# Attention step of a fused block: query-norm statistics, their root and a reduction tree in another order

**Profiler page.** One profiled execution on the slowest core, in us unless ns is written; L12 is line 12 of the kernel. 1 busy time (PEld: TensorE's weight loads), 2 busy tenths in 40 slices (PEclk: granted clock), 3 DMA queues, 4 the chain that ended last, 5 costly groups with the idle time before them and its releaser, 6 DMA issues. The chain is left out here.

```text
span 2350.6 us, 43844 instructions
## 1 busy us (share of the span) xinstructions
PE 2084.3 (89%) x14528; PEld 1221.0 (52%) x14529; DVE 1444.5 (61%) x2432; ACT 1217.9 (52%) x1798; POOL 1028.5 (44%) x1224
## 2 busy tenths in 40 slices
PE   4999899988999519899999999899989899989967
PEld 2555455545554304456556665644746666454454
DVE  4789888888887633345545654734555766444373
ACT  3787677766776313235444553633544655343363
POOL 2127878887888660124223431421332542130152
PEclk9899899999999759999999999999989999989998
DMA  4477677666755725557678694975694997775573
GB/s 128 117 199 182 148 180 166 161 166 158 181 135 122 194 87 170 144 140 204 168 186 208 153 269 127 236 208 139 160 256 100 245 255 184 205 185 160 147 165 90
DMA packets 557528, 401.42 MB, mean 171 GB/s; under 512 B 211030, under 2 KB 478422, under 8 KB 557456
## 3 DMA queue, kind: packets, MB, share of 16 engines
q1 hardware_dynamic: 512400, 328.45, 52.0%
q0 software_dynamic: 45056, 72.09, 14.6%
HBM read 310.94 MB, written 101.06 MB: 175 GB/s over the span
## 5 line engine op out<-in xcount | busy, mean ns | idle before, releaser
L1451 PE MATMUL psum<-xgt,wgu 128*128 128x256 f16 (+3 forms) x6144 | 859.3, 303 | 31.9 <-DVE wgu L1142 21.9
L1451 PEld LDWEIGHTS psum<-xgt,wgu 128*128 128x128 f16 x6144 | 551.2, 99 | 338.2 <-DVE wgu L1142 23.6
L714 POOL TENSOR_TENSOR spare<-spare 128x1 f32<-128x1 f32 x160 | 106.6, 666 | 955.4 <-PE psum L1460 459.4
L1460 PE MATMUL psum<-wdn,apair 128*128 128x512 f16 x1944 | 459.7, 388 | 50.4 <-ACT ys L920 39.9
L1004 DVE TENSOR_REDUCE mx<-psum 128x2 f32<-128x512 f32 x512 | 328.7, 684 | 61.7 <-PE psum L1310 58.4
L1219 DVE COPY xgt<-psum 128x1024 f16<-128x1024 f16 x256 | 168.1, 688 | 304.9 <-PE psum L1436 277.6
L920 ACT ACTIVATE ys<-psum,slots 128x512 f32<-128x512 f32 x256 | 162.9, 690 | 319.9 <-PE psum L1460 317.2
L1229 DVE SCALAR_TENSOR_TENSOR a<-psum,sg 128x512 f32<-128x512 f32 x128 | 88.2, 689 | 384.1 <-PE psum L1451 384.1
L1460 PEld LDWEIGHTS psum<-wdn,apair 128*128 128x128 f16 x1944 | 186.9, 99 | 254.5 <-issue 46.9
L1142 DVE SCALAR_TENSOR_TENSOR wgu<-wraw,wgu 128x1024 f16<-128x1024 f32 x256 | 311.5, 1218 | 0.8 <-ACT wgu L842 0.8
L665 POOL DMA_INDIRECT lists<-entry,dest x256 | 265.3, 1036 | 103.5 <-issue 76.8
(11 more groups left out here) (148 smaller groups left out, 1941.4 us busy)
## 6 DMA issues: line engine op xcount, KB each, us to landing
wraw<-in_L_ffn_w_gate_up_dram SPq DMA_DIRECT2D x256, 512.0 KB, 7.1
wraw<-in_L_ffn_w_down_dram SPq DMA_DIRECT2D x128, 512.0 KB, 6.6
x<-in_x_dram SPq DMA_DIRECT2D x16, 1024.0 KB
qs<-qh SPq DMA_DIRECT2D x256, 64.0 KB
xr<-in_x_dram SPq DMA_DIRECT2D x16, 1024.0 KB
out_dram<-x SPq DMA_DIRECT2D x16, 1024.0 KB
pairs<-xs SPq DMA_DIRECT2D x16, 1024.0 KB, 5.7
qs<-ql SPq DMA_DIRECT2D x128, 64.0 KB
```

The lines of the kernel that those rows point to most:

```text
L1451: mm = pe.matmul(ps_gu[:, s, h, 0:nt * P], w[:, a, k, :], xgt[:, c, k, 0:nt * P], start=(k == 0 and (a, c) == (0, 0)), stop=(k == KB - 1 a ...
L1460: mm = pe.matmul(psum[:, Y_BANK[i] + n2, :], apair[:, o, k, c * P:(c + 1) * P], w[:, a, k, :], start=(k == 0 and (a, o) == (0, 0)), stop=( ...
```

**Timings so far.**

- time, median of 3 runs: 2349.58 us (2347.34 to 2350.18)
- profiled execution, its own time: 2352.37 us
- span in the profile: 2350.6 us
- busy over the span: PE 89%, DVE 61%, ACT 52%, POOL 44%
- busy in 428.3 to 532.0 us (103.70 us): PE 92.83, DVE 87.71, POOL 83.70, ACT 71.16 us

**Task.**

```python
def reference(x, ctx_512, g_xattn, g_ffn, w_cls, bias, w_gate_up, w_down):   # x: 16 x 256 x 1024, ctx: 16 x 256 x 256
    x = x + tanh(g_xattn[0]) * xattn(layernorm(x), ctx_512, ctx_512)   # 32 query heads, 8 kv heads, D = 32
    x = x + tanh(g_ffn[0]) * moe(layernorm(x))   # 64 choices, top 8, of which 32 are experts with 512 slots, FF = 512
    return x
```

**Change tried.** DVE now takes the second half of the query statistics and their variance at the end of slot 0, behind the maxima and the head output of that slot; before, this stood in the middle of slot 1. `picks` is cut in two parts, and POOL runs the root (`norm1`) and `max_pairs` between the products and the tree; before, both stood behind the whole of `picks`. On ACT one copy of the keys (`hi_k(b + 2, 0)`) goes from slot 1 to slot 3. No operation is added or taken away.

```diff
@@ POOL @@
-            def picks(b):
+            def picks(b, part):
                 sums = pick[:].rearrange("p w t k e -> p (w t k) e")
                 picked_t = picked[:].rearrange("p w n -> p (w n)").unsqueeze(2)
-                pool.wait_ge(list_ready, b + 1)
-                for w, src in ((0, place), (1, coef)):
-                    chain(pool.tensor_tensor(pick[:, w], hot[:], src[:].unsqueeze(2).to_broadcast([P, T2, TOPK, NROUTED]),
-                                             ALU.mult))
+                if part == 0:
+                    pool.wait_ge(list_ready, b + 1)
+                    for w, src in ((0, place), (1, coef)):
+                        chain(pool.tensor_tensor(pick[:, w], hot[:], src[:].unsqueeze(2).to_broadcast([P, T2, TOPK, NROUTED]),
+                                                 ALU.mult))
+                    return
                 for half_e in (16, 8, 4, 2):
                     chain(pool.tensor_tensor(sums[:, :, 0:half_e], sums[:, :, 0:half_e], sums[:, :, half_e:2 * half_e], ALU.add))
                 chain(pool.tensor_tensor(picked_t, sums[:, :, 0:1], sums[:, :, 1:2], ALU.add))
...
                     if kv == 0 and on(b, -3) and not early(b):
-                        picks(b - 3)
-                    if kv == 1 and on(b, 2):
+                        picks(b - 3, 0)
+                    if kv == 0 and on(b, 2):
                         norm1(b + 2)
-                    if kv == 1 and on(b, 0):
+                    if kv == 0 and on(b, 0):
                         max_pairs(b, 1)
+                    if kv == 0 and on(b, -3) and not early(b):
+                        picks(b - 3, 1)
@@ ACT @@
                     if kv == 3 and on(b, 2):
+                        hi_k(b + 2, 0)
                         hi_k(b + 2, 2)
...
-                    if kv == 1 and on(b, 2):
-                        hi_k(b + 2, 0)
@@ DVE @@
-                    if kv < 2 and on(b, 2):
-                        stats_q(b + 2, kv, tally)
-                    if kv == 1 and on(b, 2):
-                        norm_var(0, tally)
+                    if kv == 0 and on(b, 2):
+                        stats_q(b + 2, 0, tally)
...
                         heads_out(b, kv - 3, tally)
+                    if kv == 0 and on(b, 2):
+                        stats_q(b + 2, 1, tally)
+                        norm_var(0, tally)
                     if kv == 1 and on(b, 2):
                         norm_shift(0, nth_norm1(b + 2))
```

**Estimate beforehand.** The prediction took POOL, nearly full, to bound the steps: its round falls from 47.8 to about 45.2 us, 11 x 2.6 = 29 us, plus perhaps 1 us in each of 3 earlier steps, about 31 us: 2319 us, range 2300 to 2341.

**After the run.** New time over old: 0.9971, so close to no change.

The changed kernel takes 2344.58 us (median, 2340.87 to 2347.43) against 2350.73 us of the kernel before beside it: ratio 0.9971, 95% interval 0.9963 to 0.9979. It is 6 us faster, where 31 us were forecast.

What follows compares the result with a forecast made beforehand.

Steps and rivals of the forecast that it cites:

- the gain isn't 14 times 3.4 us: DVE's wait for the root, 14 waits of 3.4 us (48.0 us); not won in full, as POOL is nearly full.
- the root would run right behind the products and DVE's wait go: Root starts at 474.25 instead of 477.63, where the tree started; some 0.4 us of DVE's 3.75 us wait is left.
- POOL's wait for the low half of the query: POOL's only wait seen in a step, 0.9 to 1.1 us; should go, since the query comes sooner.
- DVE to be 3.3 us earlier: DVE gets the root sooner, so its residual also comes 3.3 us earlier and falls on POOL's scatters.
- fall on POOL's scatters instead of a 16-column copy: POOL's copy, seemingly held by DVE's residual, takes 2.06 us; 1.5 to 1.8 us of it estimated saved.
- The allowance for the three first steps: The 3 steps before the 11 with both list part and query norm: perhaps 1 us gained in each.
- The prediction's hope that it would cost less there: DVE's residual on POOL's scatters instead of the copy: 1.5 to 1.8 us of the copy's 2.06 us saved.
- The 45.2 us of the prediction: POOL's round after the change, forecast to fall from 47.8 to about 45.2 us in 11 steps.

**Why the prediction was wrong: a wait off POOL's path, and a residual that stayed where it was.**

**The main cause.** A round is the time from one step's list part on POOL to that of the next; the figures are sums over ten steady rounds. In them POOL's program sets the round, and its only wait for another engine to lose was 0.9 us a round, for ACT. Removing DVE's wait of 3.7 us for the root won that 0.9 us and little else. Over ten rounds POOL's wait for ACT fell from 9.3 to 0.6 us, its busy time stayed (385.5 and 384.6 us), the scatter that now stands directly behind the tree waits 2.7 us more, and the rounds fell from 47.98 to 47.22 us, 7.6 us in all. That most of DVE's wait for the root cost nothing is shown by the run with the changed order on DVE and ACT but the old one on POOL: 25.8 of the 38.8 us of that wait are still there, and its rounds are as short (47.18 us). That POOL sets the round is shown by its own row after the change, where it waits 0.6 us of 472 for another engine (apart from the operations that DVE's residual holds, which count as busy), and borne out by two runs: one more product of 1.26 us on POOL made the round 0.93 us longer (it also delayed the root), and 1.28 us more statistics on DVE made it 0.39 us longer.

**What was right.** That the gain isn't 14 times 3.4 us because POOL is nearly full; that the root would run right behind the products and DVE's wait go; and that POOL's wait for the low half of the query would go, forecast at 0.9 to 1.1 us a round and measured at 0.87.

**The step that failed.** The prediction took DVE to be 3.3 us earlier, so that its residual (the sum that starts the second norm) would fall on POOL's scatters instead of a 16-column copy, and booked 1.5 to 1.8 us of the copy's 2.06 us as saved in each of 11 steps. Measured: nothing saved. In the step shown the residual starts 10.67 us after POOL's product before and 10.86 us after, and the copy takes 2.06 and 2.11 us; over ten rounds the held operations (copy, index and scatter) give back 0.3 us in all. The reason is the part of the change that the prediction gave no price: the variance, now in one block with the head output on DVE, is not ready sooner (1.32 and 1.31 us after the start of POOL's product), and PE and DVE then wait for each other. With POOL's order alone changed, DVE did take the root 3.4 us earlier in most rounds, as forecast. The allowance for the three first steps was too large as well: 3 us were booked, and they brought 0.55 us. With 11 x 0.9 us for POOL's wait, 0.27 us a round less for the scatters that wait longer, and 0.55 us, the same sum comes to about 7.5 us, beside 7.6 us in the ten rounds and 6 us between the medians.

**Where DVE's 3.7 us went.** The wait was taken away at one place and most of it came back at three. In ten rounds DVE waited 36.6 us less for the root, was held 12.1 us longer in the variance and 4.6 us longer in the shift (both run beside POOL's products and tree now), and waited 15.2 us more for PE. PE stalled as long as before: 2.36 us behind the root before, 2.21 us behind the block of head output, statistics and variance after. A stall was moved, not removed.

**Part by part.** With the POOL part alone, DVE in its old order, the kernel took 0.9939 of the time before (0.9922 to 0.9956); the whole change is at 0.9971 (0.9963 to 0.9979). With the POOL and DVE parts but the copy on ACT left alone it was 0.9962 (0.9948 to 0.9976). So the DVE part gave back a third to a half of what the POOL part wins; the size is uncertain, as the first and the third interval overlap a little. The DVE and ACT parts without the POOL part were at 0.9966 (0.9953 to 0.9978), as good as the whole change, with most of DVE's wait for the root still there (25.8 us in ten rounds). The gains don't add, and the waits say why: both win the same thing, POOL's wait for ACT, which is 3.9 us with the POOL part alone, 2.9 us with the other two parts, 0.6 us with all three and 9.3 us before.

**Why the residual's place would have paid little.** With the POOL part alone the residual did come 1.6 to 3.1 us earlier, and held a scatter at 2.0 to 2.65 us in place of about 1.0. The prediction's hope that it would cost less there was right only for about 0.7 us a round (POOL's busy time 384.6 to 377.7 us in ten rounds). With the residual cut to a quarter of its columns POOL was 1.8 us a round less busy, but its wait for ACT rose by 1.3 us and the round came to 46.6 us. The 45.2 us of the prediction was reached there in two rounds of ten, those with PE's clock granted in full (45.0 and 45.1 us); the rounds granted 0.96 took 46.2 to 46.6 us and those granted 0.93 took 47.3 to 47.8 us. So the loop of DVE, PE and ACT is the next limit, close behind POOL, and the sum of the prediction had no term for it.

**What stays open.** Neither the DVE part nor the ACT part was run by itself. In seven of the eight profiles the round from the eighth list part to the ninth is the longest of the ten, by 0.3 to 2.9 us; in the changed kernel one scatter in it starts 2.19 us after the one before instead of 0.30, and what held it is not shown. With the DVE and ACT parts alone the two rounds granted PE's full clock are 0.6 us shorter than the others, which the kernel with the whole change doesn't show (46.91 us at 1.00, 46.76 to 47.14 us at 0.96). The doubled product and the quarter residual are one execution each.

**What to carry to other kernels.**

Before pricing a wait, look for the engine in whose round almost nothing waits for another engine: only that engine's waits are worth their full length, and a long wait elsewhere can be refilled by the stall behind it, as it was here. An engine's busy time is not a constant of its program: an operation held up by another engine counts as busy, so compare the same operation's duration in the two traces before calling work the same. When a chain is to be started earlier, ask what else its new place runs beside, and try each part of a reordering by itself: here one part alone was better than all three.

**What the runs showed of the hardware.**

A DVE operation with two SBUF inputs (`scalar_tensor_tensor`, 128x2048, 2.35 us) stopped POOL's small operations until it ended: a 16-column copy took 2.06 to 2.11 us beside it and 0.20 us alone, and an index operation 2.07 to 2.41 us against 0.27 us. The Trainium skill says this in "SBUF — State Buffer", section "Who interferes with whom": such an instruction contends with a GpSimd instruction that reads SBUF, and the one that comes second blocks fully. The trace agrees: the copy started 0.30 us behind the DVE operation and ended 0.06 us behind its end.

The hold went the other way too: DVE's `tensor_scalar` of two columns took 1.59 us when it started 0.28 us before POOL's product, with the operation ahead of that still running, and 0.41 us when it started in the course of the product; both times it ended 0.04 us behind the product's end. In the second norm it takes 0.17 us.

A scatter issued by POOL was stopped as well: 2.56 us, ending 0.97 us behind the residual's end, where an undisturbed one takes 0.97 us. The Trainium skill, in the same section of "SBUF — State Buffer", expects that an operation which takes only the read side of the shared ports leaves descriptor generation alone, and marks this as inferred; here the measurement decides: an indirect scatter with its index in SBUF was held by a DVE operation with two SBUF inputs. Whether its reading of the index or its descriptors were held is not shown.
